# Reciprocals of softmax denominators spread over partitions by DMA through DRAM, and multiplied in by Pool

### Which function is being tuned?

```python
hs, ht = layer_norm(relu_of_normalised_x), layer_norm(h_target)
q, k, v = ht @ Wq + bq, hs @ Wk + bk, hs @ Wv + bv        # 8 heads of 32
logits = where(edge_mask != 0, q @ k.T / sqrt(32), -1e30)
probs = softmax(logits)                                   # over 2048 sources
ctx = (probs @ v).reshape(T, D)
ht = layer_norm2(ht + ctx @ Wo + bo)
out = x + ht + gelu(ht @ W1) @ W2
```

### What was edited?

Each pair's reciprocals are stored to DRAM as `[block, head, target]`, one element at a time from 128 partitions. Eight DMAs per group read them back, each repeating one head's row over 32 partitions (`rsps`). Groups 0 to 2 are multiplied in by Pool in the last pair, group 3 by Pool in the feed-forward part. TensorE's turns and spreads, the two-part splits and VectorE's `normalise` go. `Wo` and the three broadcast rows get buffers of their own and are loaded during the last pair. The project-out of group 0 stands ahead of turn 3 of the last head. Pool's splitting of the feed-forward weights starts one step earlier.

```diff
+        rden_scr = nc.dram_tensor("rden_scr", (NB, H, P), F32).ap()
+        wo = sb("wo", [P, DC, D])
+        rows2 = sb("rows2", [P, 3, D])
-        head_sel_r = sb("head_sel_r", [H, D], F32R)
+        NORM_PIECES = 2 * DC
+        rsps = [hid_place.bitcast(F32) for hid_place in (hidTh, hidTl, hidTh)]
+        rsps.append(probT[...][:, DC * GT:2 * DC * GT]...)
...
 # SyncE
+            def store_reciprocals(i, p):
+                pair = i * PAIRS_IN_BODY + p
+                sp.wait_ge(s_den, pair + 1)
+                sp.nop(nofuse=True)
+                sp.dma_start(rden_scr[bass.ds(pair * 2, 2), :, :].rearrange("b h q -> q (b h)"),
+                             rden[:, bass.ds(pair * 2, 2), :].rearrange("q b h -> q (b h)"),
+                             allow_slow_non_contiguous=True).then_inc(s_dst, 16)
+            def spread_reciprocals(g):
+                for h in range(H):
+                    c, hh = h // HG, h % HG
+                    sp.dma_start(
+                        rsps[g][HD * hh:HD * (hh + 1), c, :].rearrange("p (b q) -> p b q", q=P),
+                        rden_scr.rearrange("b h q -> h b q")[h:h + 1, g * GB:(g + 1) * GB, :].to_broadcast(
+                            [HD, GB, P])).then_inc(s_rsp[g], 16)
...
                     if not (first and p == 0):
                         store(i, DC * p - 1)
+                        store_reciprocals(i, p - 1)
                     store(i, DC * p)
...
             store(i, 1)
+            store_reciprocals(i, 0)
+            sp.wait_ge(s_qk, (NPAIR - 1) * PCH + UCH * (HID_HEAD + 1))
+            sp.wait_ge(s_dst, 16 * (NPAIR - 1))
+            spread_reciprocals(0)
+            spread_reciprocals(1)
+            sp.wait_ge(s_cn, NORM_PIECES)
+            spread_reciprocals(2)
             store(i, 2)
-            sp.wait_ge(s_mx, NPAIR * PCH)
-            sp.dma_start(wo, Wo...)            # and the three broadcast rows
+            store_reciprocals(TRIPS - 1, 1)
+            sp.wait_ge(s_pv, NPAIR * H)
+            sp.wait_ge(s_dst, 16 * NPAIR)
+            spread_reciprocals(NG - 1)
             store(TRIPS, -1)
...
 # Pool
-            WPIECES, SPLITS, SPLIT_FROM = 8, 3, 4
+            WPIECES, SPLITS, SPLIT_FROM = 8, 3, 3
+            NORM_FROM = 10
+            def normalise(g, pieces):
+                w = DC * GT // NORM_PIECES
+                for k in pieces:
+                    if k == 0:
+                        pool.wait_ge(s_cin[g], 16)
+                        pool.wait_ge(s_rsp[g], 16 * H)
+                    c, at = k * w // GT, slice(k * w % GT, k * w % GT + w)
+                    pool.tensor_tensor(cins[g][:, c, at], cins[g][:, c, at], rsps[g][:, c, at],
+                                       ALU.mult).then_inc(s_cn, 1)
...
+                    if last and p == 1 and j >= NORM_FROM:
+                        n = (j - NORM_FROM) * 2
+                        normalise(n // NORM_PIECES, (n % NORM_PIECES, n % NORM_PIECES + 1))
...
                 add_x(g)
+                if g == 0:
+                    normalise(NG - 1, range(NORM_PIECES))
...
 # ScalarE: copy_rden(2), copy_rden(3) gone
 # VectorE: rden_high, rden_low, normalise gone
             copy_full(TRIPS, -1, 2)
-            rden_high(0) ... normalise(0)
             copy_full(TRIPS, -1, 4)
             denominators(TRIPS, -1)
             middle(0)
...
 # TensorE
             def project_out(g):
                 if g == 0:
                     pe.wait_ge(s_wol, 16)
-                    pe.wait_ge(s_rtl, 2)
+                    pe.wait_ge(s_mx, NPAIR * PCH)
...
-                pe.wait_ge(s_cn, DC * (g + 1))
+                pe.wait_ge(s_cn, NORM_PIECES * max(g + 1, NG - 1))
...
             turn_probs(TRIPS, -1, 1)
             turn_probs(TRIPS, -1, 2)
-            turn_rden(0)
-            turn_rden(1)
+            project_out(0)
             turn_probs(TRIPS, -1, 3)
             context(TRIPS, -2)
-            spread(0)
             turn_probs(TRIPS, -1, 4)
...
-            project_out(0)
-            spread(1)
             context(TRIPS, -1)
             sum_parts(TRIPS, -1)
+            project_out(1)
             drained()
-            turn_rden(2)
-            turn_rden(3)
-            project_out(1)
             turn3(0)
...
                 ffn1(g)
-                if g + 2 < NG:
-                    spread(g + 2)
                 ffn2(g, range(GB - 1))
```

More of the change, by code:

```diff
@@ L130, in program @@
         ofs += 3 * D
-        head_sel = spare[0:H, ofs:ofs + D]
-        ofs += D
         small_f = spare[:, ofs:NB * PAIR]
@@ L161, in program @@
         w1l, w2h, w2l = (kst[:, h, :] for h in range(3))
-        W1L_HEAD, W2H_HEAD, W2L_HEAD = range(3)
+        W1L_HEAD, W2H_HEAD, W2L_HEAD, HID_HEAD = range(4)
+        NORM_PIECES = 2 * DC
         hidTh, hidTl = (k1[:, 3 * N + s * DC * GT:3 * N + (s + 1) * DC * GT].rearrange("p (c n) -> p c n", c=DC)
@@ L166, in program @@
                       for s in range(2))
-        rdT = q1[0:H, 1, :].rearrange("p (g s n) -> p g s n", g=2, s=2)
+        rsps = [hid_place.bitcast(F32) for hid_place in (hidTh, hidTl, hidTh)]
         w1h_c, w1l_c = (w.rearrange("p (c f) -> p c f", c=DC) for w in (w1h, w1l))
@@ L174, in program @@
         cins = [cin0[:], cin1[:], cin2[:], cin_rest]
+        rsps.append(probT[:, :, :, :].rearrange("p b s t -> p (b s t)")[:, DC * GT:2 * DC * GT].rearrange(
+            "p (c n) -> p c n", c=DC))
         m1 = mask[:, 1, :, :].rearrange("p a n -> p (a n)")
-        s2_bc = m1[:, 0:D]
-        b2_bc = m1[:, D:2 * D]
-        bo_bc = m1[:, 2 * D:3 * D]
+        s2_bc, b2_bc, bo_bc = (rows2[:, k, :] for k in range(3))
         hid = m1[:, 1024:2048].rearrange("p (b d) -> p b d", d=D)
@@ L182, in program @@
         ht2 = vals[:, 0:2 * GB, :]
-        wo = m1[:, 2048:2048 + DC * D].rearrange("p (c n) -> p c n", c=DC)
         score = [ctx.enter_context(nc.psum_tensor(f"score{i}", [P, CH], F32)) for i in range(2)]
@@ L268, in program @@
         s_xr = sem("x_loaded")
[L269 to L273, removed]
         s_cn = sem("context_normalised")
+        s_dst = sem("reciprocals_stored")
+        s_rsp = [sem(f"reciprocals_spread{g}") for g in range(NG)]
         s_wo = sem("output_projected")
@@ L522, in load_ahead @@
                 sp.dma_start(htin[:], rows(ht_scr, 0)).then_inc(s_htin, 16)
+                sp.dma_start(wo[:], Wo.rearrange("(c p) n -> p c n", p=P)).then_inc(s_wol, 16)
+                sp.wait_ge(s_bst, 16)
+                for row, v in ((s2_bc, ln2_scale), (b2_bc, ln2_bias), (bo_bc, bias_scr)):
+                    sp.dma_start(row, v.rearrange("(a d) -> a d", a=1).to_broadcast([P, D])).then_inc(s_w3, 16)
             def body(i, first, last):
@@ L537, in _ @@
             store(i, -1)
+            store_reciprocals(i, -1)
             store(i, 0)
@@ L540, in _ @@
             store(i, 1)
-            store(i, 2)
-            sp.wait_ge(s_mx, NPAIR * PCH)
[L545 to L548, removed]
+            store_reciprocals(i, 0)
[5 more added lines that the diff above has]
+            spread_reciprocals(2)
+            store(i, 2)
+            store_reciprocals(TRIPS - 1, 1)
+            sp.wait_ge(s_pv, NPAIR * H)
+            sp.wait_ge(s_dst, 16 * NPAIR)
+            spread_reciprocals(NG - 1)
             store(TRIPS, -1)
@@ L573, in _ @@
             pool.memset(ident[:], 0.0).then_inc(s_zero, 1)
-            pool.memset(head_sel, 0.0).then_inc(s_zero, 1)
             pool.memset(half_neg[:], -0.5).then_inc(s_const, 1)
@@ L581, in _ @@
             pool.tensor_scalar(nmask_r[:], nmask_i[:], 1.0, None, ALU.is_equal).then_inc(s_rowsf, 1)
[L582 to L586, removed]
             pool.wait_ge(s_const, 1)
@@ L849, in _ @@
                     step(i, w, False, False)
[L851 to L855, removed]
             for w in range(PV_LAG):
@@ L888, in _ @@
             copy3(0)
-            copy_rden(2)
-            copy_rden(3)
             for g in range(NG):
@@ L1002, in _ @@
             low(4)
-            dve.wait_ge(s_const, 2)
-            dve.tensor_copy(head_sel_r[:], head_sel).then_inc(s_hsel, 1)
             dve.tensor_reduce(part_sel[:], ident[:].rearrange("p (j d) -> p d j", d=HD), AX.X,
@@ L1097, in _ @@
                     step(i, w, False, False)
[L1099 to L1117, removed]
             def middle(g):
@@ L1153, in middle @@
                 gelu_low(g - 1, 7)
-                if g == 0:
-                    normalise(1)
                 dve.wait_ge(s_mv3, GB * (g + 1))
@@ L1189, in _ @@
             copy_full(TRIPS, -1, 2)
[L1190 to L1194, removed]
             copy_full(TRIPS, -1, 4)
@@ L1198, in _ @@
             hidden_low(0)
-            rden_low(2)
-            rden_low(3)
             for g in range(NG):
@@ L1206, in _ @@
                         gelu_low(g, f)
-                if g + 2 < NG:
-                    normalise(g + 2)
                 for j in range(GB - 1):
@@ L1404, in _ @@
                     step(i, w, False, False)
```

(18 more changed lines are left out.)

### Where does the old version spend its time?

How to read it: one execution, slowest core, us unless ns; L and a number is a source line. 1 busy time by engine, 2 the same in 40 slices (tenths; PEclk the granted TensorE clock), 3 DMA queues, 4 the chain that set the end, 5 groups by cost and what they waited for, 6 DMA issues and landing times.

```text
span 694.8 us, 14882 instructions
## 1 busy us (share of the span) xinstructions
PE 663.1 (95%) x5638; PEld 506.4 (73%) x5638; DVE 549.2 (79%) x1035; ACT 527.5 (76%) x804; POOL 233.5 (34%) x374
## 2 busy tenths in 40 slices
PE   4988499999999999999999999999999998999998
PEld 2555177777777777777777777777777776889887
DVE  6976379889888888988888898888888887746632
ACT  4645179998998999999899999999999973543541
POOL 3445006404611640461164046016304420322231
PEclk9999689999999999999999999999999999999999
DMA  8988960060033006003300600330060012020210
GB/s 298 344 196 200 340 205 1 8 183 10 1 116 83 1 9 183 8 2 126 73 2 8 183 9 1 134 65 1 10 242 10 9 39 88 13 92 1 91 61 31
DMA packets 37808, 60.48 MB, mean 87 GB/s; under 512 B 2765, under 2 KB 28138, under 8 KB 35562
## 3 DMA queue, kind: packets, MB, share of 16 engines
q1 hardware_dynamic: 37738, 59.53, 28.4%
HBM read 40.65 MB, written 10.49 MB: 74 GB/s over the span
## 4 chain that ended last, share of the span: by engine, by line
PE 88%; issue 3%; DVE 3%; ACT 3%; DMA 2%; POOL 1%; SPq 0%; POOLq 0%; DVEq 0%; ACTq 0%
PE score L1310 17%; PE pv L1340 17%; PE trB L1328 12%; PE trC L1328 12%; PE trA L1328 10%; PE score L1247 2%; PE score L1434 2%; DMA parts_scr<-mask 1%; PE trA L1461 1%; PE trB L1261 1%; PE pv L1461 1%; PE trB L1461 1%; PE trA L1463 1%; PE trA L1462 1%; PE trA L1354 1%
## 5 line engine op out<-in xcount | busy, mean ns | idle before, releaser
L1054 DVE CUSTOM_DVE_ANT_0 prob<-score,mask 128x1024 f32<-128x1024 f32 x256 | 302.3, 1218 | 21.4 <-PE score L1310 21.4
L797 ACT ACTIVATE prob<-prob,minrow 128x2048 f32<-128x2048 f32 x128 | 256.1, 2000 | 7.7 <-POOL minrow L674 5.5
L1310 PE MATMUL score<-kst,qst 128*128 128x512 f32 x512 | 184.6, 442 | 8.7 <-DMA qst<-parts_scr 5.8
L674 POOL TENSOR_SCALAR minrow<-minhalf 128x1 f32<-128x1 f32 x128 | 36.9, 288 | 313.0 <-DVE minhalf L1054 271.3
L1340 PE MATMUL pv<-probT,vals 128*32 128x256 f32 x2048 | 123.8, 382 | 0.0
L633 POOL TENSOR_SCALAR mask<-mask 128x256 f32<-128x256 int32 x112 | 120.6, 1077 | 8.9
L1328 PE MATMUL trB<-ident,prob 128*128 128x128 f32 x704 | 108.4, 277 | 0.6 <-ACT prob L797 0.2
L1328 PE MATMUL trC<-ident,prob 128*128 128x128 f32 x704 | 107.4, 275 | 0.4 <-DVE probT L1032 0.2
L1328 PEld LDWEIGHTS trB<-ident,prob 128*128 128x128 f32 x704 | 83.0, 141 | 27.3 <-issue 8.6
L1328 PE MATMUL trA<-ident,prob 128*128 128x128 f32 x640 | 97.9, 276 | 1.6 <-ACT prob L797 1.5
L1328 PEld LDWEIGHTS trC<-ident,prob 128*128 128x128 f32 x704 | 83.4, 141 | 20.2 <-ACT prob L797 6.2
(11 more groups left out here) (157 smaller groups left out, 782.1 us busy)
## 6 DMA issues: line engine op xcount, KB each, us to landing
mask<-in_adj SPq DMA_DIRECT2D x8, 2048.0 KB, 9.7
kst<-qst SPq DMA_DIRECT2D x64, 128.0 KB, 2.4
qst<-parts_scr SPq DMA_DIRECT2D x32, 256.0 KB, 10.0
parts_scr<-mask SPq DMA_DIRECT2D x8, 512.0 KB, 7.4
ctx_scr<-csum SPq DMA_DIRECT2D x16, 128.0 KB, 1.9
mask<-in_L_gnn_W SPq DMA_DIRECT2D x2, 1024.0 KB, 6.3
htin<-ht_scr SPq DMA_DIRECT2D x4, 512.0 KB, 5.7
mask<-in_x SPq DMA_DIRECT2D x4, 512.0 KB, 4.0
```

What stands on the lines that cost most here:

```text
L674: pool.tensor_scalar(minrow[:, t % (MR // 2):t % (MR // 2) + 1], minhalf[:, 2 * t % MR:2 * t % MR + 1], minhalf[:, (2 * t + 1) % MR:(2 * t ...
L797: act.activation(a, a, ACT.Exp, bias=minrow[:, t % (MR // 2):t % (MR // 2) + 1], scale=-1.0, accum_out=denrow[:, p % 2, c, h:h + 1]).then_ ...
L1054: dve.tensor_tensor_reduce(out=prob[:, (t + PR // 2) % PR, half * CH:(half + 1) * CH], in0=score[n % 2][:], in1=mask[:, p % 2, c, half * C ...
L1310: mm = pe.matmul(score[n % 2][:, k * GT:(k + 1) * GT], qst[:, p % 2, h, c * P:(c + 1) * P], kst[:, h, at:at + GT], start=True, stop=True)
```

### What were the times without the change?

| what | value |
|---|---|
| median of 3 runs | 696.26 us (695.26 to 696.5) |
| the profiled execution's own time | 696.62 us |
| its span in the profile | 694.8 us |
| TensorE matmul busy | 663.1 us (95%) |
| VectorE busy | 549.2 us (79%) |
| ScalarE busy | 527.5 us (76%) |
| Pool busy | 233.5 us (34%) |
| share of TensorE in the chain that ended last | 88% |
| TensorE busy, 320 to 545 us (three stretches of 75) | 74.93, 74.95, 74.91 us |
| TensorE busy, 580 to 600 us | 18.19 us, VectorE 15.13, ScalarE 13.66, Pool 5.61 |

### Did it help?

Run time went up by 0.81%.

The changed kernel takes 701.67 us (median of 5, 700.49 to 703.49) against 696.26 before. The ratio is 1.0081, 95% interval 1.0068 to 1.0093: slower by 0.8%.

What follows compares the result with a forecast made beforehand. After the last pair's scores TensorE was the bound, waiting on a chain through VectorE and the DMA queue. Terms -3 + 0.5 + 2.3 came near nothing: 695.8 us, range 692.6 to 699.8.

Steps and rivals of the forecast that it cites:

- Two spreads (products that repeat the reciprocals over partitions) off TensorE: In the feed-forward part, two spreads of 1.12 and 1.13 us leave TensorE; counted as 2.3 us gained.
- The earlier project-out: Group 0's project-out before the last head's turns lets `middle(0)` start early: about 0.6 us, as denominators move near 574.6 us.
- 0.3 us for the copies: At the start of GELU, copies that are gone save 0.3 us.
- Pool's products make a minimum 1.2 us late: In the last pair, two Pool products of 0.71 us behind three splits delay the next minimum about 1.2 us; 0.5 us lost.
- The last store takes about 8 us: SyncE waits for the last reciprocals' store; targets land near 595.5 us, VectorE waits, second feed-forward product loses about 2.5 us.
- 50 ns a word on the DMA engines: Last store: 2,048 single words, 128 per DMA engine, estimated 50 ns each plus some 2 us fixed, about 8 us.
- The strongest way to slower: Last store at 84 ns a word takes over 12 us, TensorE waits some 4 us more, 700 us; slower overall 0.33.
- The ideal sum: Gains from spreads, `middle(0)` and copies before added costs: 2.3 + 0.6 + 0.3, about 3 us.

### Why was the prediction wrong?

The prediction said: near nothing, 695.8 us, at most 699.8. The kernel took 701.67. **The main cause of the slowdown is the load of the next group's targets, which stands in SyncE's list behind the last store of reciprocals; that store writes single neighbouring words and took 11.5 us to complete. VectorE waited 10.7 us for the targets and TensorE 4.0 us for VectorE, and TensorE went on at its low clock for 6.7 us.** With only that load moved ahead of the wait for the store the kernel took 694.77 us. With the same bytes stored in runs of 64 bytes it took 693.18, and with the single words 64 bytes apart 692.91 (one execution); these two scale the context with other values than its reciprocals, so they price the store and are no replacement.

- *Two spreads (products that repeat the reciprocals over partitions) off TensorE, 2.3 us.* Right: 1.1 us between the two feed-forward products of group 0, and 1.3 us from group 1's turns to group 2's.
- *The earlier project-out brings only 0.6 us, and 0.3 us for the copies, since the last denominators move back to 574.6 us.* The denominators came at 574.9, and the feed-forward part began 1.2 us earlier. But the early project-out did not bring this. With the project-out back in its old place that part began another 1.1 us earlier, at 585.06 us, so the gain comes from what was removed, and the move costs. (Counted from the first turns of the last head, it began after 22.3 us before, 20.8 after the change and 19.5 with the project-out in its old place; one execution each.) It also makes the store start later: back in the old place, the store started 4.7 us earlier and the kernel took 696.06 us.
- *Pool's products make a minimum 1.2 us late and cost 0.5 us.* The lateness is right: that minimum came 3.75 us after the one before it (550.17 to 553.92) instead of 2.59 (550.31 to 552.90). The cost is not shown: the last head's turns began at 565.41 us instead of 565.14, but anywhere from 564.15 to 565.53 in the five kernels of the experiments, which have the same products on Pool. Not foreseen: the project-out waits 1.6 us for Pool's last two products.
- *The last store takes about 8 us, the targets land near 595.5 us, and the second product loses 2.5 us.* This step failed. The path was the right one, store, spreads, context, targets, VectorE, TensorE, but the terms were too small. (The prediction's sum takes 2.3 us for it where its text has 2.5.) The store took 11.5 us, the issues up to the targets 8.4 instead of 7, the load 6.3 instead of 6, and the targets landed at 601.3. The second feed-forward product of group 0 took 16.2 us against 8.9 before, a loss of 7.3.
- *50 ns a word on the DMA engines.* The reasoning was wrong, not only the figure. The engines had passed all packets in 1.4 us, about 7 ns of one engine's time a packet (8.1% of 16 x 11.5 us / 2,064). The other 9 us were the wait for completion. The whole store took 3.8 us when the words lay 64 bytes apart, and still 9.5 us when their number was halved.
- *The clock.* The prediction counted a wait at its own length. TensorE waited 4.0 us, and the low clock from 603.7 to 610.4 us makes the larger part of the other 3.3 us: 6.39 us of matmuls at half the clock are an estimated 3.2 us lost. It came and went with the wait. With half the words TensorE waited 3.7 and 0.9 us and then ran 6.2 us at 0.50; with the store in 64-byte runs it did not wait, and the granted clock from 600 to 610 us was 1.00. Another 1.4 us were lost to the low clock at the start of the first product, 586.2 to 590 us.
- *The strongest way to slower: over 12 us for the store, 4 us more on TensorE, 700 us.* That is nearly what happened in time, but by luck: this rival charged 84 ns a word to the DMA engines, which took about 7, and it left out the low clock, which cost more than the 1.7 us that were missing.

The ideal sum, 3 us faster if no chain is late, is borne out in its size, though not term by term: 693.18 and 692.91 us with a quick store are 3.4 and 3.0 us below their own measurements of before.

What stays open: why the clock is low at the start of the first feed-forward product in some profiled executions and not in others. It was so in the changed kernel and in the kernel with the project-out in its old place, and not with the store in 64-byte runs or the targets loaded first. TensorE's busy time from 567 to 587 us does not tell these apart: 16.1 and 17.3 us in the first two, 16.8 and 16.0 us in the other two. With the targets loaded first the ten runs scatter over 4 us, and no trace shows why. Open too is what in the memory makes close words slow.

### What carries over to other kernels?

A transposing store of single words can be cheap on the DMA engines and dear in completion (here 1.4 and 9 us): let nothing that somebody waits for stand in the same list behind its wait, or write it in runs and turn it elsewhere, which was not tried here. When a list of DMAs gets a new wait, follow every later issue to the engine that needs it, and from there to what else stands in that engine's list: here a load that had nothing to do with the reciprocals cost the time. Of the kernels tried, the one that only moves this load ahead is the one to use: it computes the layer and took 694.77 us, 0.3% less than before. A wait of TensorE is worth more than its length where the clock falls with it, so price it with the matmuls behind it at the low clock.

### What did the runs show of the hardware?

A store of 2,048 neighbouring 4-byte words in DRAM left the DMA engines within 1.4 us and was complete 11.5 us after its issue; 1,024 such words took 9.5 us; 2,048 words 64 bytes apart 3.8 us; 8 KB in 64-byte runs landed in 1.4 us. After a wait of 3.8 us TensorE ran at the granted clock of 0.50 for 6.7 us.
